# Splitting chunk 6 of the image early and drawing query and key of the last three chunks ahead of their values

## The edit

The high and low part of x of chunk 6 get a place of their own, in the columns of `vlo` that later hold the low values of chunks 6 and 7. ScalarE writes them after the values of chunk 3, and GpSimd makes the low part between those of chunks 4 and 5. The slot of `ring` that chunk 6 had goes to chunk 7. TensorE draws query and key of chunk 6 right after those of chunk 5, and those of chunk 7 after the first half of chunk 5's values; the values of chunk 6 follow, in the PSUM banks of query and key, and those of chunk 7 last. The order of ScalarE and VectorE in the last three chunks follows this. The loops over pairs of chunks are written out, with constant indices in place of register ones, and the empty semaphore instruction (`apart`) in front of some operations falls away. Nothing is computed that was not before, and nothing is left out.

```diff
+        xs_of = [xs[:, n % 2] for n in range(NCH)]
+        xs_of[NCH - 2] = vlo[:, 24 * C:24 * C + 2 * CT * CHUNK].rearrange("p (a c n) -> p a c n", a=2, c=CT)
+        xs_of[NCH - 1] = xs[:, 0]
+        XS_NO = {n: i + 1 for i, n in enumerate((2, 3, 4, 6, 5, 7))}
         onorm = stage[:, 0:QT * C].rearrange("p (t c) -> p t c", c=C)
         mx_t = mx[:, :].rearrange("p (t c) -> p t c", c=NCH)
         ident = cst[:, K_ID:K_ID + P]
...
-            def project_next(b, c2, s):
-                e = b * (NCH - 2) + c2 * 2 + (s - 1)
+                            first_maxima(b, 0, qt, False)
+            def project_next(b, n):
+                e = b * (NCH - 2) + XS_NO[n]
                 pe.wait_ge(xs_hi, e)
-                project_qk(s, e)
-                keys_ready(b * NCH + c2 * 2 + s)
-                for qt in range(2):
-                    first_maxima(b, c2, s, qt)
-            def project(b, c2, s):
-                n = b * NCH + c2 * 2 + s
-                project_next(b, c2, s)
+                project_qk(n, e)
+            def project(b, n):
+                project_next(b, n)
+                keys_ready(b, n - 1)
+                pair(b, n - 1, 0)
                 for j in range(QT):
                     if j % 2 == 0:
-                        pe.wait_ge(v_lo, n * 2 + (j // 2 + 1))
-                    project_v(s, j, 2 + j // 2)
+                        values_free(b, n - 1, j // 2)
+                    project_v(n, j, 2 + j // 2)
                     if j == 1:
-                        for qt in range(2, QT):
-                            first_maxima(b, c2, s, qt)
+                        pair(b, n - 1, 1)
+            def value_half(n, v, bank):
+                for j in (2 * v, 2 * v + 1):
+                    project_v(n, j, bank)
             def project_last(b):
-                c2, n = NCH // 2 - 1, b * NCH + NCH - 2
-                project_next(b, c2, 0)
-                pe.wait_ge(v_lo, n * 2 + 1)
-                for j in range(2):
-                    project_v(0, j, 2)
-                for qt in range(2, QT):
-                    first_maxima(b, c2, 0, qt)
-                project_next(b, c2, 1)
-                for j in range(2, QT):
-                    project_v(0, j, 0)
-                for qt in range(2, QT):
-                    first_maxima(b, c2, 1, qt)
-                pe.wait_ge(v_lo, n * 2 + 3)
-                project_v(1, 0, 2)
-                keys_ready(b * NCH + NCH)
-                for qt in range(QT):
-                    first_maxima(b, c2 + 1, 0, qt)
-                for j in range(1, QT):
-                    project_v(1, j, 2 + j // 2)
+                m = NCH - 3
+                project_next(b, m)
+                keys_ready(b, m - 1)
+                project_next(b, m + 1)
+                pair(b, m - 1, 0)
+                pair(b, m - 1, 1)
+                values_free(b, m - 1, 0)
+                value_half(m, 0, 2)
+                keys_ready(b, m)
+                project_next(b, m + 2)
+                pair(b, m, 0)
+                values_free(b, m - 1, 1)
+                value_half(m, 1, 3)
+                pair(b, m, 1)
+                keys_ready(b, m + 1)
+                value_half(m + 1, 0, 0)
+                pair(b, m + 1, 0)
+                keys_ready(b, m + 2)
+                value_half(m + 1, 1, 1)
+                pair(b, m + 1, 1)
+                pair(b, m + 2, 0)
+                values_free(b, m, 0)
+                value_half(m + 2, 0, 2)
+                pair(b, m + 2, 1)
+                values_free(b, m, 1)
+                value_half(m + 2, 1, 3)
...
                 for qt in range(QT):
-                    if values is not None and qt in (0, 3):
-                        pe.wait_ge(v_lo, values + qt // 3)
+                    if values is not None and qt in (0, 2, 3):
+                        pe.wait_ge(v_lo, values + max(qt - 1, 0))
                     if t == 0:
                         if qt < 3:
                             pe.wait_ge(o_norm, n * 3 + qt + 1)
...
-            def next_x(b, c2, s):
-                n = b * NCH + c2 * 2 + s
-                s1 = (s + 1) % 2
-                act.wait_ge(x_in[s1], b * (16 * NCH // 2) + c2 * 16 + (48 if s else 32))
-                act.wait_ge(v_ps, n * 2 + 4)
-                act.activation(xs[:, s1, 0], img[:, :, bass.ds(c2 * (2 * CHUNK) + (s + 1) * CHUNK, CHUNK)],
-                               ACT.Copy).then_inc(xs_hi, 1)
+            def next_x(b, n):
+                act.wait_ge(x_in[n % 2], b * (16 * NCH // 2) + (n // 2) * 16 + 32)
+                if n != NCH - 2:
+                    act.wait_ge(v_ps, (b * NCH + (NCH - 4 if n == NCH - 1 else n - 2)) * 2 + 6)
+                act.activation(xs_of[n][:, 0], img[:, :, n * CHUNK:(n + 1) * CHUNK], ACT.Copy).then_inc(xs_hi, 1)
...
-            def projected(b, c2, s, ahead):
-                if ahead:
-                    next_x(b, c2, s)
-                qk_rows(b, c2, s)
+            def projected(b, n):
+                if n:
+                    next_x(b, n + 1)
+                qk_rows(b, n)
                 for v in range(2):
-                    value_rows(b, c2, s, v, 2 + v)
+                    value_rows(b, n, v, 2 + v)
+                if n == 3:
+                    next_x(b, NCH - 2)
             def projected_last(b):
-                c2 = NCH // 2 - 1
-                next_x(b, c2, 0)
-                qk_rows(b, c2, 0)
-                value_rows(b, c2, 0, 0, 2)
-                qk_rows(b, c2, 1)
-                value_rows(b, c2, 0, 1, 0)
-                for v in range(2):
-                    value_rows(b, c2, 1, v, 2 + v)
+                m = NCH - 3
+                next_x(b, m + 2)
+                for n in (m, m + 1):
+                    qk_rows(b, n)
+                value_rows(b, m, 0, 2)
+                qk_rows(b, m + 2)
+                for n, v, bank in ((m, 1, 3), (m + 1, 0, 0), (m + 1, 1, 1), (m + 2, 0, 2), (m + 2, 1, 3)):
+                    value_rows(b, n, v, bank)
...
+            def qk_rows_lo(b, n):
+                px = slice(n * CHUNK, (n + 1) * CHUNK)
                 for i, (dst, to, fr, hi) in enumerate(((q_st, 64, 0, 0), (k_st, 32, 64, 64))):
-                    dve.wait_ge(qk_hi, n * 3 + (i + 1))
-                    dve.scalar_tensor_tensor(dst[to:to + 32, px], ps[fr:fr + 32, s, :],
+                    dve.wait_ge(qk_hi, (b * NCH + n) * 3 + (i + 1))
+                    dve.scalar_tensor_tensor(dst[to:to + 32, px], ps[fr:fr + 32, n % 2, :],
                                              cst[fr:fr + 32, K_BIAS + BQK:K_BIAS + BQK + 1],
                                              f(dst[hi:hi + 32, px]), ALU.add, ALU.subtract).then_inc(qk_lo, 1)
-                if not first:
-                    for p in range(0 if second else 1, QT // 2):
-                        first_maxima(b, c2, s, p)
-                for v in values:
-                    value_rows_lo(b, c2, s, v, 2 + v)
+            def projected(b, n):
+                if n > 1:
+                    first_maxima(b, n - 1, 0)
+                qk_rows_lo(b, n)
+                if n:
+                    for p in range(0 if n == 1 else 1, QT // 2):
+                        first_maxima(b, n - 1, p)
+                for v in range(2):
+                    value_rows_lo(b, n, v, 2 + v)
+            def projected_last(b):
+                m = NCH - 3
+                qk_rows_lo(b, m)
+                first_maxima(b, m - 1, 0)
+                qk_rows_lo(b, m + 1)
+                first_maxima(b, m - 1, 1)
+                qk_rows_lo(b, m + 2)
+                first_maxima(b, m, 0)
+                first_maxima(b, m, 1)
+                value_rows_lo(b, m, 0, 2)
+                first_maxima(b, m + 1, 0)
+                first_maxima(b, m + 1, 1)
+                first_maxima(b, m + 2, 0)
+                value_rows_lo(b, m, 1, 3)
+                first_maxima(b, m + 2, 1)
...
-                    projected(b, 0, s, early=True)
-                with dve.Fori(1, NCH // 2 - 1) as c2:
-                    for s in range(2):
-                        projected(b, c2, s)
-                c2 = NCH // 2 - 1
-                projected(b, c2, 0, values=(0,))
-                projected(b, c2, 1, values=())
+                for n in range(NCH - 3):
+                    projected(b, n)
+                projected_last(b)
                 m = b * M_PER_IMAGE
-                for p in range(QT // 2):
-                    first_maxima(b, NCH // 2, 0, p)
                 dve.wait_ge(f_free, b * PAIRS + PAIRS)
                 minus_maxima()
                 maxima_rows(0, m)
-                value_rows_lo(b, c2, 0, 1, 0)
-                value_rows_lo(b, c2, 1, 0, 2)
+                value_rows_lo(b, NCH - 2, 0, 0)
+                value_rows_lo(b, NCH - 2, 1, 1)
                 low(0, b * (NCH * NT))
-                value_rows_lo(b, c2, 1, 1, 3)
+                value_rows_lo(b, NCH - 1, 0, 2)
+                value_rows_lo(b, NCH - 1, 1, 3)
```

(85 more changed lines are left out.)

## The program it belongs to

```python
xf = x.reshape(b, c, n)
q = jnp.einsum('oc,bcn->bon', wq, xf) + bq[None, :, None]
k = jnp.einsum('oc,bcn->bon', wk, xf) + bk[None, :, None]
v = jnp.einsum('oc,bcn->bon', wv, xf) + bv[None, :, None]
scores = jnp.einsum('bdi,bdj->bij', q, k)
attn = jax.nn.softmax(scores, axis=-1)
out = jnp.einsum('bcj,bij->bci', v, attn)
return out.reshape(b, c, h, w) + x
```

## Baseline

| what | value |
|---|---|
| median of 3 runs | 2857.34 us (2857.06 to 2857.83) |
| the profiled execution's own time | 2857.8 us |
| its span | 2856.0 us |
| PE busy | 2815.2 us (99%) |
| DVE busy | 2086.0 us (73%) |
| ACT busy | 1550.4 us (54%) |
| POOL busy | 539.0 us (19%) |
| chain that ended last | PE 92%, DVE 6%, issue 1%, ACT 1% |

### Profiler output for the unedited kernel

The page is one execution under the profiler, slowest core; times in us unless marked ns, Lnnn a source line. Parts: engine busy times, 40 slices in busy tenths (PEclk is TensorE's granted clock), DMA queues, the critical chain, the costliest instruction groups (busy, mean ns, idle before and its releaser), DMA issues.

```text
span 2856.0 us, 56084 instructions
## 1 busy us (share of the span) xinstructions
PE 2815.2 (99%) x20372; PEld 2643.8 (93%) x20372; DVE 2086.0 (73%) x3514; ACT 1550.4 (54%) x2779; POOL 539.0 (19%) x738
## 2 busy tenths in 40 slices
PE   8999999999999999999999999999999999999999
PEld 7999999998899999999889999999988999999997
DVE  7777777687777777768787777776878777776677
ACT  5555555534655555563465555555346555555534
POOL 4354002360300000236030000023602000011350
PEclk9999999999999999999999999999999999999999
DMA  2100000100200000010120000001011000000101
GB/s 92 72 8 8 0 0 0 57 1 26 93 1 0 0 0 0 0 57 1 35 84 1 0 0 0 0 0 57 1 59 60 1 0 0 0 0 0 57 1 59
DMA packets 22742, 59.67 MB, mean 21 GB/s; under 512 B 1890, under 2 KB 4196, under 8 KB 21348
## 3 DMA queue, kind: packets, MB, share of 16 engines
q1 hardware_dynamic: 22628, 58.14, 5.9%
HBM read 37.36 MB, written 20.77 MB: 20 GB/s over the span
## 4 chain that ended last, share of the span: by engine, by line
PE 92%; DVE 6%; issue 1%; ACT 1%; DMA 0%; DVEq 0%; ACTq 0%; POOL 0%; SPq 0%; POOLq 0%
PE ps L488 17%; PE ps L490 17%; PE ps L489 17%; PE ps L359 8%; PE ps L366 7%; PE ps L347 7%; PE ps L348 7%; PE ps L349 7%; DVE mx L1078 1%; PE ps L530 1%; PE ps L353 1%; DVE qk L1102 1%; PE ps L472 1%; DVE vlo L1048 1%; PE ps L373 0%
## 5 line engine op out<-in xcount | busy, mean ns | idle before, releaser
L1048 DVE TENSOR_TENSOR ring<-ps,ring 128x512 fp32r<-128x512 f32 x1084 | 739.9, 683 | 575.3 <-ACT ps L901 561.0
L488 PE MATMUL ps<-vhi,ring 128*128 128x258 f32 x4096 | 1159.1, 283 | 0.3
L490 PE MATMUL ps<-vhi,ring 128*128 128x258 f32 x4096 | 1155.9, 282 | 0.0
L489 PE MATMUL ps<-vlo,ring 128*128 128x256 f32 x4096 | 1151.7, 281 | 0.0
L900 ACT ACTIVATE ring<-ps 128x512 fp32r<-128x512 f32 x1024 | 612.9, 599 | 819.0 <-PE ps L359 819.0
L489 PEld LDWEIGHTS ps<-vlo,ring 128*128 128x128 f32 x4096 | 774.2, 189 | 44.9
L488 PEld LDWEIGHTS ps<-vhi,ring 128*128 128x128 f32 x4096 | 775.2, 189 | 35.9 <-DVE stage L1144 6.1
L490 PEld LDWEIGHTS ps<-vhi,ring 128*128 128x128 f32 x4096 | 775.0, 189 | 0.0
L901 ACT ACTIVATE ps<-ps 128x512 f32<-128x512 f32 x1024 | 607.2, 593 | 0.0
L1072 DVE TENSOR_REDUCE mx<-ps 128x1 f32<-128x512 f32 x896 | 591.6, 681 | 0.8 <-PE ps L366 0.8
L359 PE MATMUL ps<-qk 128*128 (+1 forms) x1024 | 410.8, 402 | 9.3 <-DVE ring L1048 6.7
(11 more groups left out here) (233 smaller groups left out, 3894.1 us busy)
## 6 DMA issues: line engine op xcount, KB each, us to landing
image<-x SPq DMA_DIRECT2D x32, 512.0 KB, 4.5
out<-stage SPq DMA_DIRECT2D x64, 256.0 KB, 2.4
vhi<-d_store SPq DMA_DIRECT2D x4, 1952.0 KB, 7.7
vlo<-d_store SPq DMA_DIRECT2D x4, 1952.0 KB, 12.6
stage<-weights SPq DMA_DIRECT2D x4, 488.0 KB, 3.4
d_store<-whi SPq DMA_DIRECT2D x1, 1952.0 KB, 6.1
d_store<-wlo SPq DMA_DIRECT2D x1, 1952.0 KB, 11.1
stage<-weights SPq DMA_DIRECT2D x6, 288.0 KB, 3.0
```

The costliest lines, as they stand in the source:

```text
L488: pe.matmul(ps[:, qt, 0:VC], hi, vhi_t[:, t, :], start=(t == 0), stop=False)
L489: pe.matmul(ps[:, qt, 0:C], hi, vlo_t[:, t, :], start=False, stop=False)
L490: last = pe.matmul(ps[:, qt, 0:VC], lo, vhi_t[:, t, :], start=False, stop=(t == NT - 1))
L1048: return dve.tensor_tensor(o, a, f(b_), ALU.subtract)
```

## Measured

The kernel needs nearly the same time, 0.25% less.

| | median, us | range, us | ratio to before, 95% interval |
|---|---|---|---|
| before | 2857.34 | 2856.18 to 2861.03 | |
| changed | 2850.41 | 2849.92 to 2851.40 | 0.9975 [0.9965, 0.9986] |

Each kernel ran nine times. The changed one is 6.93 us faster, 0.25%. First the head of the page of the changed kernel: busy time, share of the span, instructions.

A forecast was written before the change was run, and what follows sets the result against it. VectorE was taken to be as full as TensorE in the projection stage, with time to win only at its end. Two images at 1.8 us and two at 0.6 give 4.8, less about 1.3: 3.5 us, so 2853.8 us, range 2849.5 to 2858.0.

The forecast's parts named there:

- steady chunks: Projection stage before its end: VectorE's work, 5.2 us per chunk, is only reordered, so these chunks should keep their pace.
- the 1.8 us for an image whose clock falls: End of the projections: gain counted for an image whose TensorE clock falls, as in image 1; two such images assumed.
- the 18 value matmuls ahead of the transposes: End of the projections, before the transposed maxima: at half clock they take roughly 3 us where 1.5 would do.
- the number of images: Sum over the images' projection ends: two images gain 1.8 us each and two gain 0.6 us each, 4.8 us.
- faster by over 0.2%: Whole kernel: outcome given a chance of 0.2, beside 0.7 for within 0.2% and 0.1 for slower by over 0.2%.
- The gain without the clock: End of the projections: 0.6 us for an image whose clock stays up, as in image 2; two such images assumed.
- The 0.65 us credited for moving one subtraction behind the negated maxima: End of the projections, VectorE: one value subtraction of 0.65 us moves behind the negated maxima, which the transposes can follow directly.
- VectorE's waits: Last three chunks: VectorE starts with rows that ScalarE has only just made, costing 0.1 to 0.3 us each.
- everything that stands against the change: Moved subtraction, early split and VectorE's starts on fresh rows: about 1.3 us taken off the 4.8 us gain.
- The 1.06 us that ScalarE spends on the early split: Projections, ahead of the rows of chunk 4: the early split costs ScalarE 1.06 us.
- The moved subtraction behind the maxima: Start of attention: it stands ahead of the second probability tile and may give back up to 0.65 us.
- The feared outcome: Projections: VectorE stalls and spread gaps lower TensorE's clock, 2 us lost per image, 2865 us; slower by over 0.2% had 0.1.

## Review

### Why the prediction had the direction right and half the gain

**The main cause.** The change gains mainly because TensorE no longer waits, idle for 1.34 and 0.51 us, for the keys of the last chunk and for the maxima banks, and so keeps its clock at 2.4 GHz at the end of the projections and the start of attention. With that wait merely filled by matmuls nobody reads, and the old order and loops kept, the kernel took 2852.86 us against 2857.24: 4.4 of the 6.9 us. In its profile the clock withheld in the 20 us around the end of each image's projections (20 us times what the granted clock lacks of 1.00, summed over the four images) fell from 10.4 to 3.6 us, as it did in the changed kernel. The other 2.5 us come from the new order and from the written-out loops; no run separates these two in full.

**What was right.** The prediction, 2853.8 us in a range of 2849.5 to 2858.0, said that the steady chunks would keep their pace, that the win lies at the end of the stage, and that of the 1.8 us for an image whose clock falls 1.2 are the clock. All three held in their kind. From chunk 3 to 4 and from 4 to 5 TensorE takes 5.25 to 5.28 us in both kernels (image 2); the transposes follow the last reduction in 0.41 us where 1.90 us passed before. The estimate of 1.8 us for an image whose clock falls was near: images 1 and 3 gained 2.08 and 1.81 us up to the first weighing of values.

**A reading that was off.** The prediction took the 18 value matmuls ahead of the transposes for 12 in 2 us, so 3 us where 1.5 would do. The profile's count of 12 takes in two that had begun before the stretch. In the kernel before, the 18 ran from 765.81 to the transposes at 769.32, 3.5 us. Such matmuls begin 0.21 us apart at the 1.2 GHz level and 0.12 us apart at 2.4 GHz, at which 18 would take 2.1 us:

```profile
765.81 0.41 PE L347 MATMUL ps<-whi,ring 128*128 128x256 f32 x1
766.02 0.42 PE L348 MATMUL ps<-wlo,ring 128*128 128x256 f32 x1
...
768.97 0.28 PE L347 MATMUL ps<-whi,ring 128*128 128x256 f32 x1
769.08 0.28 PE L348 MATMUL ps<-wlo,ring 128*128 128x256 f32 x1
```

Both figures were too low by about the same, so the difference, 1.4 us and not 1.5, hardly moved the sum.

**The step that failed: the number of images.** The sum took two images with a lost clock and two without. The kernel before loses it in three: over 20 us from the end of the projections on, the granted clock is 0.83, 0.74, 1.00 and 0.91 for images 0 to 3. And it was counted only up to the transposes. In images 0 and 1 the clock was low again in the first microseconds of attention; from first weighing to the next image's projections image 0 took 660.64 us before and 659.41 after, image 1 661.59 and 660.63. That is 2.2 us more. Image 3 gave 1.65 us back there: in the changed kernel its attention starts at half clock (rest of the program 662.68 us before, 664.33 after). With the wait at the start of attention filled too, this rest took 663.13 us, so 1.2 of the 1.65 us are the clock. The chances followed the sum: "faster by over 0.2%" had 0.2 where "within 0.2%" had 0.7, and 0.25% was measured. The range reached to 2849.5 us and so held the 2850.41 by 0.9 us; it was wide enough for a sum that had half the gain.

**The gain without the clock, 0.6 us per image forecast.** Between the kernel with its wait filled and the changed one, both with the same granted clock over these 20 us, the time from the first projection to the first weighing differs by 1.33 us in image 0 and 0.32, 0.35 and 0.57 us in images 1 to 3, where in image 3 the clock of the filled kernel fell just ahead of its first weighing. Against the kernel before, image 2, whose clock stayed up, gained 0.31 us where 0.6 was forecast. The 0.65 us credited for moving one subtraction behind the negated maxima came mostly to nothing: VectorE's last reduction is only 0.24 to 0.26 us earlier in images 1 to 3 than with the wait filled. With the loops alone written out it was 0.06 to 0.11 us earlier, so the new order has 0.13 to 0.20 us. Image 0 gains more of both, 0.64 us by the loops and 0.61 us by the order. New waits stand against it, in the changed kernel's timeline of image 1:

```profile
740.18 1.06 ACT L812 ACTIVATE vlo<-image 128x1024 fp32r<-128x1024 f32 x1
...
741.32 2.41 POOL L1658 TENSOR_TENSOR vlo<-image,vlo 128x1024 fp32r<-128x1024 f32 x1 [2.85 <-ACT vlo L812]
...
743.68 2.41 POOL L1658 TENSOR_TENSOR ring<-image,ring 128x1024 fp32r<-128x1024 f32 x1
...
746.14 0.73 PE L391 MATMUL ps<-ring,whi 128*128 128x512 f32 x2 [0.43 <-POOL ring L1658]
...
747.63 1.52 DVE L1112 SCALAR_TENSOR_TENSOR qk<-ps,cst,qk 32x512 fp32r<-32x512 f32 x2 [0.64 <-ACT qk L819]
```

GpSimd makes the low part of chunk 6 in 2.41 us before that of chunk 5, so query and key of chunk 5 wait 0.43 us for it, and VectorE, which now starts with ScalarE's rows and not with maxima, waits 0.64 us. That is as long as the subtraction that moved, and it comes in every image (0.62 to 0.64 us), which may be why so little was won; no run tests this. For VectorE's waits the forecast had 0.1 to 0.3 us in each of the last three chunks. The wait for chunk 5 was longer, and the rows of chunks 6 and 7 brought none, so their sum was about right for an image. But the prediction's sum took 1.3 us in all four images together for everything that stands against the change, and four waits of 0.64 us already make 2.6 us. TensorE's wait for GpSimd had no term. The 1.06 us that ScalarE spends on the early split ahead of the rows of chunk 4 made nobody wait in image 1: VectorE takes these rows, at 742.90, without idling.

**The moved subtraction behind the maxima.** It was priced at up to 0.65 us per image ahead of the second probability tile. An attention whose clock stayed up took 659.13 to 659.25 us up to the next image with the old order and 659.30 to 659.41 us with the new one: 0.1 to 0.3 us, and what else the new order does to the attention is in this figure too.

**The feared outcome.** 2865 us, with the clock falling over more of the stage because the gaps are spread, did not come. The waits of the new order are 0.2 to 0.4 us on TensorE, with work between them, and the clock over image 1's projections (718.90 to 767.30) was 1.00.

**The clock gate.** The Trainium skill, "TensorE: Matmul & The Clock Gate", Part 1: The HAM clock gate, says that the array's clock is gated to half unless recent activity releases it, and that a kernel of short bursts with waits between them pays for it again and again. The trace agrees: clock withheld, 10.4 us, went to 3.6 us with the wait at the end of the projections filled, and from 3.6 us to none in the changed kernel with the wait at the start of attention filled. But the same waits do not cost it every time: image 2 of the kernel before had them and kept 1.00.

### What to carry to other kernels

On an engine that is 99% busy, a wait of 1 to 2 us can cost more than its length: price it with the granted clock of the microseconds behind it, and look at every repetition of the stage, not only at the first. Where the wait can't be removed, matmuls into a free PSUM bank that nobody reads are a cheap way to learn what it costs; here they won 4.4 us in one place and 2.4 us in another. Moving work behind a wait on a second engine that is also full shortens the chain only by what the waits between the engines leave of it.

### What the runs showed of the hardware that was not expected

- The same wait does not always cost the clock. Image 2 of the kernel before idles for 1.33 us and 0.51 us like the others and keeps a granted clock of 1.00; with the loops alone written out, the same image with such waits had 0.91, and image 0, which had 0.83 before, had 1.00. What decides between them was not isolated.
- Extra matmuls made a program faster: 7 per image took it from 2857.24 to 2852.86 us, and in the changed kernel 9 per image from 2850.41 to 2848.04 us.
- The kernel before does not lose the same amount of clock in each run, and the time follows. Of its 22 runs beside the experiments, six had a mean granted clock of 0.998 and took 2855.35 to 2856.35 us; sixteen had 0.996 and took 2856.76 to 2859.83 us. The nine of the changed kernel all had 0.999 and lie within 1.5 us, and the six with the remaining wait filled had 1.000 and lie within 1.7 us. So the clock makes part of the spread of the kernel before, and not all of it.
